# Coefficient rows from a column repeated as TensorE weights, in a fused layer-norm and linear kernel

## What was changed

The three diagonal products on VectorE, their buffer and the matrix of ones are removed. TensorE now takes one coefficient column (128x1), repeated 128 times along the free axis, as its weights, and the identity as the moving operand: the result has that column's 128 coefficients along the free axis, on every partition. There are 4 such blocks of 128 columns to a bank, with three bf16 parts accumulated in each, so 48 matmuls of 128 columns stand for 12 of 512. VectorE's sums sA2 no longer wait for the fourth row (s_row), but for the normalization of the last tile.

```diff
-    diag = part(early, 16, 12)
-    ones = sb("ones", [128, 128], BF16)
...
-        vector.memset(ones[:, :], 1.0)
...
             for i in range(3):
                 vector.drain()
-                vector.tensor_copy(sab3[i][:, :], left[:, :])
+                op = vector.tensor_copy(sab3[i][:, :], left[:, :])
...
-            vector.drain()
-            for c in range(NCH):
-                wait_normalized(vector, 7, c)
-            eye = ident[:, :].unsqueeze(1).to_broadcast([128, 2 * NT, 128])
-            for i in range(3):
-                v = sab3[i][:, :].unsqueeze(2).to_broadcast([128, 2 * NT, 128])
-                out = diag[:, 2048 * i:2048 * (i + 1)].rearrange("p (t n) -> p t n", n=128)
-                vector.tensor_tensor(out, eye, v, ALU.mult).then_inc(s_dg, 1)
+            op.then_inc(s_dg, 1)
...
         vector.drain().then_inc(s_sa, 1)
-        vector.wait_ge(s_row, 4)
+        for c in range(NCH):
+            wait_normalized(vector, 7, c)
         for i in range(4):
             add_tile(i, tiles(sA2), quarter(1, 0), quarter(1, 1), ALU.add)
...
-                tensor.wait_ge(s_dg, 3)
+                tensor.wait_ge(s_dg, 1)
...
-                    for k in range(3):
-                        n = 2048 * k + 1024 * half + 512 * i
-                        mm = tensor.matmul(acc[6 + i][:, :], ones[:, :], diag[:, n:n + 512],
-                                           start=(k == 0), stop=(k == 2))
+                    for t in range(4):
+                        n = NT * half + 4 * i + t
+                        for k in range(3):
+                            mm = tensor.matmul(acc[6 + i][:, 128 * t:128 * (t + 1)],
+                                               sab3[k][:, n:n + 1].to_broadcast([128, 128]), ident[:, :],
+                                               start=(k == 0), stop=(k == 2))
                     mm.then_inc(s_row, 1)
```

## The program it belongs to

```python
h1 = layernorm(x)                      # x: 8192 x 4096
x1 = x + (h1 + h1)                     # = s1 * x + b1, with one s1 and one b1 for each token
h  = layernorm(x1)
y  = x1 + h @ (aa * tanh(kk * W)).T + bias     # W: 4096 x 4096
```

## The kernel as it stood

| | |
|---|---|
| Time, median of 3 runs | 470.55 us (469.57 to 470.6) |
| Profiled execution, span of its slowest core | 469.1 us (all cores 462.4 to 469.1) |
| TensorE matmul busy | 433.2 us, 92% |
| VectorE busy | 321.2 us, 68% |
| ScalarE busy | 193.8 us, 41% |
| GpSimd busy | 209.7 us, 45% |
| HBM traffic | 247 GB/s over the span |

### Profiler output for the unedited kernel

How to read it: one execution, slowest core, us unless ns; L and a number is a source line. 1 busy time by engine, 2 the same in 40 slices (tenths; PEclk the granted TensorE clock), 3 DMA queues, 4 the chain that set the end, 5 groups by cost and what they waited for, 6 DMA issues and landing times.

```text
span 469.1 us, 7171 instructions; the slowest of 8 cores (462.4 to 469.1 us)
## 1 busy us (share of the span) xinstructions
PE 433.2 (92%) x2250; PEld 207.7 (44%) x2250; DVE 321.2 (68%) x475; ACT 193.8 (41%) x181; POOL 209.7 (45%) x188
## 2 busy tenths in 40 slices
PE   1656698999999999889999999999999999999997
PEld 1633344544444444334444444444444444444444
DVE  1788678587543999999785847465666666677552
ACT  0487768737824423134424242423333333333000
POOL 0222102222440953646747475658482838385300
PEclk9869999999999999999999999999999999999999
DMA  7999999975999719469997979696969495966101
GB/s 176 313 297 301 314 339 287 303 228 171 287 304 319 292 67 313 187 199 314 311 329 208 326 210 324 195 312 217 309 211 343 163 317 195 329 205 250 68 23 68
DMA packets 36469, 116.39 MB, mean 248 GB/s; under 512 B 4816, under 2 KB 5072, under 8 KB 36432
## 3 DMA queue, kind: packets, MB, share of 16 engines
q1 hardware_dynamic: 23472, 84.43, 57.1%
q0 software_dynamic: 5760, 18.88, 12.3%
q10 hardware_dynamic: 7200, 12.62, 7.3%
HBM read 99.14 MB, written 16.78 MB: 247 GB/s over the span
## 4 chain that ended last, share of the span: by engine, by line
PE 69%; DMA 12%; DVE 7%; DVEq 7%; issue 2%; SPq 2%; ACT 2%; ACTq 0%
PE acc L769 55%; PE acc L747 11%; DMA wr<-wpieces 8%; DMA early<-x 4%; DVEq L483 3%; PE acc L718 2%; SPq L291 1%; DVE h2T L507 1%; DVEq L524 1%; DVEq L536 1%; DVE early L507 1%; DVE late L507 1%; DVE late L472 1%; PE acc L732 1%; DVE early L528 1%
## 5 line engine op out<-in xcount | busy, mean ns | idle before, releaser
L684 ACT ACTIVATE late<-wr,consts_sb 128x1024 bf16<-128x1024 f32 x48 | 53.2, 1143 | 99.2 <-PE acc L769 40.8
L684 ACT ACTIVATE early<-wr,consts_sb 128x1024 bf16<-128x1024 f32 x48 | 53.6, 1144 | 83.1 <-PE acc L769 37.0
L769 PE MATMUL acc<-h2T,late 128*128 128x512 bf16 (+1 forms) x400 | 85.0, 370 | 1.3 <-DVE late L528 1.3
L769 PE MATMUL acc<-h2T,early 128*128 128x512 bf16 x384 | 84.8, 379 | 0.0
L747 PE MATMUL acc<-early,h2T 128*128 128x512 bf16 x256 | 59.8, 382 | 5.5 <-ACT early L628 5.4
L769 PEld LDWEIGHTS acc<-h2T,late 128*128 128x128 bf16 x400 | 39.0, 98 | 45.8 <-issue 2.3
L769 PEld LDWEIGHTS acc<-h2T,early 128*128 128x128 bf16 x384 | 37.6, 98 | 45.3
L747 PE MATMUL acc<-late,h2T 128*128 128x512 bf16 x256 | 57.0, 379 | 0.0
L541 DVE SCALAR_TENSOR_TENSOR early<-acc,early 128x512 f32<-128x512 f32 x48 | 33.2, 692 | 32.8 <-PE acc L769 29.3
L541 DVE SCALAR_TENSOR_TENSOR late<-acc,late 128x512 f32<-128x512 f32 x48 | 33.2, 692 | 31.6 <-PE acc L769 28.2
L372 POOL TENSOR_TENSOR early<-early 128x512 f32<-128x512 f32 x24 | 36.6, 1525 | 37.2 <-DMA early<-xt 24.8
(11 more groups left out here) (59 smaller groups left out, 431.8 us busy)
## 6 DMA issues: line engine op xcount, KB each, us to landing
wr<-wpieces SPq DMA_DIRECT2D x128, 512.0 KB, 7.8
early<-x SPq DMA_DIRECT2D x24, 512.0 KB, 13.8
early<-xt POOLq DMA_DIRECT2D x24, 256.0 KB, 7.3
late<-xt POOLq DMA_DIRECT2D x24, 256.0 KB, 7.1
yt<-early ACTq DMA_DIRECT2D x24, 256.0 KB, 6.1
yt<-late ACTq DMA_DIRECT2D x23, 256.0 KB, 6.0
h2T<-x SPq DMA_DIRECT2D x8, 512.0 KB, 18.6
y<-late POOLq DMA_DIRECT2D x16, 256.0 KB, 7.2
```

The source lines that it names most:

```text
L684: scalar.activation(slot[b, j % 2][:, k * PW:(k + 1) * PW], wr[w % RING][:, :], AF.Tanh, bias=0.0, scale=kk[:, :]).then_inc(s_wt, 1)
L769: mm = tensor.matmul(acc[bank][:, 128 * cols.start:128 * cols.stop], slot[b, j % 2][:, k * 128:(k + 1) * 128], a[:, cols, k * 128:(k + 1) ...
```

## Expected

From 119 us on TensorE was taken to set the time, unbroken but for two waits for VectorE's sums of weights. 470.55 - 2.64 (waits) + 0.25 (row matmuls) = 468.2 us, range 466.6 to 470.1.

## Measured

Faster: a run takes 0.66% less time than it did.

The changed kernel takes 466.94 us (median of 4 runs, 466.79 to 467.84) against 470.58 us for the kernel before in the same job (469.57 to 471.61). The ratio is 0.9934, 95% interval 0.9911 to 0.9957: between 2.0 and 4.2 us less. The profiled execution took 467.84 us, and its slowest core spans 466.5 us (all cores 462.1 to 466.5). Two of the 16 runs of the kernel before in the later job of the experiments ran in a slower state of the chip (545.12 and 551.03 us) and are left out of every median and ratio.

The account below looks back on a forecast made before the run.

Parts of the forecast that it names:

- The mechanism: VectorE's second sums of h run at about 135.5 us, inside its gap, so the subtraction begins near 152.7 instead of 156.01 us.
- VectorE's diagonals: Three diagonal products, 6.69 us together, vanish where VectorE waits for TensorE right after, so worth nothing by themselves.
- VectorE's chain: From the subtraction to the sums TensorE waits for, VectorE's work comes some 3.3 us earlier, more than the 2.64 us needed.
- The two waits: TensorE's waits of 1.31 and 1.33 us for VectorE's sums of weights vanish, saving 2.64 us.
- The row matmuls: On TensorE, 48 matmuls of 128 columns replace 12 of 512: 0.25 us more in both halves, from 66 ns apiece.
- The rival: Repeated-column weights load unhidden, 98 ns plus 53 ns for each of 48: 7.2 against 2.6 us, about 472.5 us; slower 0.06.

## Looking back

### Why the prediction was right

It forecast 468.2 us, in a range of 466.6 to 470.1, and 466.94 us were measured, near the lower end of the range: 3.64 us less than before in the same job, with an interval of 2.0 to 4.2 us, where 2.4 us less had been forecast. The mechanism was right, and the size of two terms was off.

**The main cause.** VectorE's second set of sums of h waited for the last row matmul only because its memory held the diagonals, and everything behind it in VectorE's fixed list came that much later, down to the sums of weights that TensorE waited for at about 195 and 207 us. With that wait put back into the changed kernel, and nothing else, the kernel took 471.33 us, 1.0012 times the time before (0.9992 to 1.0031), and both waits of TensorE were back on all eight cores, 1.0 to 1.6 us each. With the sums started at once, TensorE's stretch from the last transposes to the end shrank from 346.10 to 343.16 us, averaged over the cores.

**VectorE's diagonals are worth nothing by themselves.** So it was said, because VectorE waits for TensorE right behind them. With the three products put back as additional work (6.70 us), and the sums still not waiting, the kernel took 467.54 us, 0.9931 times the time before, which is the whole gain. After the change the freed time shows up as idle time: 12.60 us ahead of the next eviction instead of 3.54.

**VectorE's chain would come some 3.3 us earlier, more than the waits need.** Against TensorE's progress on core 2 the subtraction of quarters of h that heads the chain came 3.24 us earlier, and the sums of weights that TensorE waits for 3.5 us. That the chain moves as one block was not right: the subtraction took 8.02 us before and 4.62 us after on core 2, and 8.95 us after on core 3, where GpSimd's arithmetic ran beside it from its start (that this is the reason is not shown); there the first of these sums of weights came only 2.0 us earlier, and a wait of 0.7 us was left. With the sums of h held up until half of the rows were done, about 2.1 us later than at once, the kernel took 467.83 us (0.9940), and TensorE's stretch stayed at 343.07 us. The gap in VectorE's list took in that delay; held up until the last row, 12.1 us later than at once, the sums reached past it.

**The two waits were put at 2.64 us in all, and that was too little.** Reckoned from start to start on core 2, the two stretches that held the waits got 1.47 and 1.49 us shorter, not 1.31 and 1.33, and a third product, for which the profile prints no wait, had started 0.16 us late. VectorE's sums of weights had ended 0.25 us before that product (197.70 + 3.95 against 201.90 us), as they had ended 0.26 us before the two products with a printed wait. The sum is 3.12 us. The idle time printed for TensorE runs from the modelled end of the last matmul, 0.16 us after the point at which the next would have started in an unbroken stream: 16 matmuls are printed as 3.62 us long and follow each other every 3.45 or 3.46 us. The Trainium skill, Perfetto Trace Analysis, section "Tensor Engine Instruction (MATMUL, LD_WEIGHTS)", says that the end of a TensorE instruction in a trace is estimated from its size and a delay of SBUF, and not observed; these rows agree, since consecutive groups overlap by those 0.16 us.

**The row matmuls were put at 0.25 us more, and that was too much.** They took 0.09 us more in the two sets together: 1.34 us for 24 matmuls of 128 columns against 1.29 or 1.30 for 6 of 512. The 66 ns apiece came from a printed duration of 16 transposes, 1.05 us, which includes the same tail; to the start of the next matmul these took 119.78 - 118.89 = 0.89 us, 56 ns each, and the row matmuls 1.34 / 24 = 56 ns as well. The rival, that weights read from one repeated column load slowly and in the open and give 472.5 us, did not come about: the 48 loads are recorded at 98 ns each, as the ordinary ones are, but together they kept the load path busy for only 2.8 us. They overlap each other and the matmuls.

Weight loads in the changed kernel, 130 to 150 us, by line (count, busy us, mean ns, idle before):

```profile
L740 PEld LDWEIGHTS acc<-late,h2T 128*128 128x128 bf16 x80 | 7.7, 98 | 9.0
L724 PEld LDWEIGHTS acc<-consts_sb,sab 128*128 128x128 bf16 x48 | 2.8, 98 | 0.5
```

**What is left.** 3.12 - 0.09 = 3.03 us is what core 2's stretch lost, and the ratio 0.9934 of the measured times amounts to 3.1 us, so the two agree. The two corrected terms account for 0.64 of the 1.26 us by which the forecast was too high. The other 0.6 us are the distance of the medians' difference, 3.64 us, from 3.03, and no run gives them to the change: in a later job the two variants that kept the gain lay 2.69 and 2.40 us below the kernel before (467.54 and 467.83 against 470.23 us). The start of the kernel, up to the last transposes, ended anywhere from 116.4 to 123.4 us by core and execution, so a few tenths there are not the change's to claim.

### What to carry to other kernels

Where two engines work through fixed lists, ask of each wait whether the data or only the memory asks for it. Here a buffer that lay over the place of a later result put 12.41 us of idle time into VectorE's list, and on core 2 TensorE ran 3.12 us late for it; taking the buffer off gave back those 3.12 us, while the 6.69 us of work removed with it gave nothing. Price an engine's waits from start to start of its instructions, not by the idle time printed, when the ends are modelled.

### What the runs showed of the hardware

A column of 128 coefficients, repeated along the free axis as a TensorE weight, loads as fast as ordinary weights: 24 matmuls of 128 columns, each with a load of its own, took 1.34 us, 56 ns each, where 6 of 512 columns took 1.29, and 16 transposes with ordinary weights took 0.89 us, 56 ns each as well. The Trainium skill, TensorE: Matmul & The Clock Gate, section "Back-to-back issue gap", gives about 56 ns at 128 columns as the gap of an isolated matmul and about 81 ns in a stream of loads and matmuls. By the second figure the 48 would have taken 3.9 us, an estimate from that page; the trace shows 2.68 us, so here the stream ran at the page's isolated gap.
